# Blocks of nodes laid from the back in a two-layer graph network with routed experts

### What is the reference?

```python
def _rgcn_layer(x, W, self_w, b, src, dst, edge_type, num_nodes):      # N 2500, D 256, 8 relations, 40000 edges
    xW = jnp.einsum('ni,rio->rno', x, W)
    msg = xW[edge_type, src]
    agg = jax.ops.segment_sum(msg, dst, num_segments=num_nodes)        # dst is sorted
    return agg + x @ self_w + b
...
x = x + L2(relu(L1(_layernorm(x))))                # two such layers
h = _layernorm(x)
probs = softmax(h @ gate_w + gate_b)               # 8 experts, the best one, places by cumsum in order of the nodes
kept = pos < C                                     # C = ceil(1.25 * 2500 / 8)
x = x + (relu(buf @ w1 + b1) @ w2 + b2)[place] * (prb * kept)      # nan_to_num ahead of the last sum
```

### What does the change do?

Empty places stand ahead of the first block instead of behind the last one: block 0 has 68 nodes and all others 128, so that each block ends 7 chunks of edges sooner. Block 18's products are spread over ten chunks instead of six (other blocks: fourteen, as before). Block 18 is added, sent and gated inside the loop over chunks, ahead of the last block. A one-element Sqrt on ScalarE is put in ahead of the last batch's routing. The mask of absent nodes becomes a `max` with `away` (1 for an absent node, else -8).

```diff
-LAST = N - (NK - 1) * P
+BEFORE = NK * P - N                      # 60
-STEPS_OF = PER_BLOCK - 2
+AHEAD = BEFORE * PER_BLOCK // P          # 7
 def closes(b):
-    return CHUNKS if b == NK - 1 else (NK - 1) * PER_BLOCK + 2 if b == NK - 2 else (b + 1) * PER_BLOCK + LATE
+    return CHUNKS if b == NK - 1 else (b + 1) * PER_BLOCK - AHEAD + (LATE if b < NK - 2 else LATE - 2)
 def opens(b):
-    return (b - HELD) * PER_BLOCK + 2 * PER_BLOCK + EARLY
+    return (b - HELD) * PER_BLOCK + 2 * PER_BLOCK + EARLY - AHEAD
+def steps_of(b):
+    return PER_BLOCK - 2 if b < NK - 2 else PER_BLOCK - 6
 def w_steps_after(b, u):
-    first, slots = (closes(b) + 2, STEPS_OF) if b < NK - 2 else (closes(b) + 1, CHUNKS - closes(NK - 2) - 1)
+    first, slots = closes(b) + 2, steps_of(b)
 def finish_after(b):
-    return closes(b) + PER_BLOCK
+    return closes(b) + 2 + steps_of(b)
 def added_after(b):
-    return finish_after(b) + 2
+    return finish_after(b) + (b < NK - 2)
+def gated_after(b):
+    return added_after(b) + 1 + (b < NK - 2)
...
 # rows of a block in HBM
-            return t[b * P:b * P + rows_of(b), :]
+            return t[max(b * P - BEFORE, 0):(b + 1) * P - BEFORE, :]
...
 # scalar, layer 2
+                    if l == 1 and u == batch_at(LATE_BATCH - 1) + 18:
+                        nc.scalar.activation(other_table[:, :], ones[0:1, 0:1], ACT.Sqrt)
...
 # tensor: sum_gate and the gate of block 18
-                    if l == 1 and c == 30:
+                    if l == 1 and c == 8:
                         sum_gate()
...
+                if l == 1:
+                    gate(NK - 2)
                 for w in range(W_STEPS):
                     weight_step(S, l, NK - 1, w)
...
 # vector
-                    V.tensor_tensor(t[4], t[4], here[:, k0:k1], ALU.mult)
+                    V.tensor_tensor(t[4], t[4], away[:, k0:k1], ALU.max)
...
+                    if c == opens(NK):
+                        dve.wait_ge(S["w_done"], NK - HELD + 1)
+                        if l == 0:
+                            dve.wait_ge(S["zeroed"], NK - HELD + 2)
...
 # vector, behind the last chunk of layer 2
-                    for b in range(NK - 2, NK):
-                        add_block(S, b)
+                    add_block(S, NK - 1)
                     route_all(LATE_BATCH)
```

More of the change, by code:

```diff
@@ L55 @@
 LAST_CHUNKS = CHUNKS - (GROUPS - 1) * GROUP_CHUNKS
-WINDOW_PASSES = -(-N // WIN)
+WINDOW_PASSES = -(-NK * P // WIN)
 EXPERTS, FF = 8, 1024
@@ L128, in turned_until @@
 def turned_until(chunk):
-    return (sum(turn_after(b) <= chunk for b in range(NK)), sum(added_after(k) < chunk for k in range(NK - 2)))
+    return (sum(turn_after(b) <= chunk for b in range(NK)), sum(gated_after(k) <= chunk for k in range(NK - 1)))
 def normalised_after(k):
@@ L166, in build @@
         tri = sb("tri", [P, P])
-        here = sb("here", [P, NK])
+        away = sb("away", [P, NK])
         ones = sb("ones", [128, 128])
@@ L259, in rows_of @@
         def rows_of(b):
-            return P if b < NK - 1 else LAST
+            return slice(0 if b else BEFORE, P)
         bank = [ctx.enter_context(nc.psum_tensor(f"bank{i}", [128, 512], F32)) for i in range(8)]
@@ L339, in node_rows @@
         def node_rows(t, k0, k1):
-            return t[k0 * P:k1 * P, :].rearrange("(k p) d -> p k d", p=P)
+            return t[k0 * P - BEFORE:k1 * P - BEFORE, :].rearrange("(k p) d -> p k d", p=P)
         def block_rows(t, b):
-            return t[b * P:b * P + rows_of(b), :]
+            return t[max(b * P - BEFORE, 0):(b + 1) * P - BEFORE, :]
         block = ctx.enter_context(nc.Block())
@@ L352, in _ @@
             for i in range(4):
-                k0, k1 = 5 * i, min(5 * i + 5, NK - 1)
+                k0, k1 = max(5 * i, 1), 5 * i + 5
                 sp.dma_start(x_rows[:, k0:k1, :], node_rows(io["x"], k0, k1)).then_inc(x_in[i], 16)
             sp.wait_ge(rest_zero, 1)
-            sp.dma_start(x_rows[0:LAST, NK - 1, :], block_rows(io["x"], NK - 1)).then_inc(x_in[3], 16)
+            sp.dma_start(x_rows[rows_of(0), 0, :], block_rows(io["x"], 0)).then_inc(x_in[3], 16)
             sp.dma_start(bias_rows[0:B2_AT, :], io["L0_ffn_b1"].rearrange("e (t c) -> (e t) c", c=128))\
@@ L375, in _ @@
             for i in range(5):
-                k0, k1 = 4 * i, min(4 * i + 4, NK - 1)
+                k0, k1 = max(4 * i, 1), 4 * i + 4
                 rows_normalised(sp, 4 * i + 4)
                 sp.dma_start(node_rows(table[0], k0, k1), f_rows[:, k0:k1, :]).then_inc(L[0]["table_in"], 16)
-            sp.dma_start(block_rows(table[0], NK - 1), f_rows[0:LAST, NK - 1, :]).then_inc(L[0]["table_in"], 16)
+            sp.dma_start(block_rows(table[0], 0), f_rows[rows_of(0), 0, :]).then_inc(L[0]["table_in"], 16)
             def load_w1(e):
@@ L475, in _ @@
         def _(pool):
-            pool.memset(rows[64:128, NK - 1, :], 0.0)
+            pool.memset(rows[0:64, 0, :], 0.0)
             pool.drain().then_inc(rest_zero, 1)
@@ L481, in _ @@
             pool.memset(ones[:, :], 1.0)
-            pool.iota(token_i[:, :], pattern=[[P, NK]], base=0, channel_multiplier=1)
+            pool.iota(token_i[:, :], pattern=[[P, NK]], base=-BEFORE, channel_multiplier=1)
             pool.iota(key_iota_i[:, :], pattern=[[1, KEYS]], base=0, channel_multiplier=0)
@@ L497, in _ @@
             pool.tensor_copy(token_f[:, :], token_i[:, :])
-            at = PER_BLOCK - LATE
+            at = PER_BLOCK - LATE + AHEAD
             pool.tensor_copy(bound[:, 0, :], bound_i[:, 0, at:at + CHUNKS])
-            at = PER_BLOCK - EARLY
+            at = PER_BLOCK - EARLY + AHEAD
             pool.tensor_copy(bound[:, 1, :], bound_i[:, 0, at:at + CHUNKS])
-            at = HELD * PER_BLOCK - LATE
+            at = HELD * PER_BLOCK - LATE + AHEAD
             pool.tensor_copy(bound[:, 2, :], bound_i[:, 1, at:at + CHUNKS])
@@ L552, in _ @@
                     pool.indirect_dma_start(
-                        disp, bass.IndirectOffsetOnAxis(ap=slot_to[0:rows_of(k), k:k + 1], axis=0),
-                        rows[0:rows_of(k), k, :], None,
+                        disp, bass.IndirectOffsetOnAxis(ap=slot_to[:, k:k + 1], axis=0),
+                        rows[:, k, :], None,
                         bounds_check=EXPERTS * SLOTS - 1, oob_is_err=False).then_inc(disp_in, 16)
@@ L590, in _ @@
             for j in range(3):
-                nc.scalar.activation(edges_f[0:EDGE_ROWS, j, 1:EDGE_TILES], edges_i[0:EDGE_ROWS, j, 1:EDGE_TILES], ACT.Copy)
-                nc.scalar.activation(edges_f[:, j, 0], edges_i[:, j, 0], ACT.Copy).then_inc(edges_as_f, 1)
+                place = float(BEFORE) if j == 0 else 0.0
+                nc.scalar.activation(edges_f[0:EDGE_ROWS, j, 1:EDGE_TILES], edges_i[0:EDGE_ROWS, j, 1:EDGE_TILES], ACT.Copy,
+                                     bias=place)
+                nc.scalar.activation(edges_f[:, j, 0], edges_i[:, j, 0], ACT.Copy, bias=place).then_inc(edges_as_f, 1)
             act.wait_ge(var_ready, 1)
@@ L635, in relu_rows @@
                     act.wait_ge(S["evicted"], b + 1)
-                    act.dma_start(block_rows(table[1], b), f_rows[0:rows_of(b), b, :]).then_inc(L[1]["table_in"], 16)
+                    act.dma_start(block_rows(table[1], b), f_rows[rows_of(b), b, :]).then_inc(L[1]["table_in"], 16)
             def send_rows(b):
                 act.wait_ge(L[1]["evicted"], b + 1)
-                act.dma_start(block_rows(out, b), x_rows[0:rows_of(b), b, :]).then_inc(over_out, 16)
+                act.dma_start(block_rows(out, b), x_rows[rows_of(b), b, :]).then_inc(over_out, 16)
             def clear(S, b):
@@ L668, in route @@
                 for k in range(*BATCHES[j]):
-                    if nth or k >= NK - 2:
+                    if nth or k == NK - 1:
                         take_x(k, nth)
@@ L710, in _ @@
                                 clear(S, b)
-                    for b in range(NK - 2) if l == 1 else ():
-                        if u == finish_after(b) + 3:
+                    for b in range(NK - 1) if l == 1 else ():
+                        if u == added_after(b) + 1:
                             send_rows(b)
+                    if l == 1 and u == batch_at(LATE_BATCH - 1) + 18:
+                        nc.scalar.activation(other_table[:, :], ones[0:1, 0:1], ACT.Sqrt)
                     if l == 1 and u == 60:
                         split_w1(0)
-                    for k in range(NK - 2) if l == 1 else ():
-                        if u == added_after(k) + 1:
+                    for k in range(NK - 1) if l == 1 else ():
+                        if u == gated_after(k):
                             take_x(k)
@@ L723, in _ @@
                             exponentials(j)
-                for b in range(NK - 2, NK):
-                    if l == 0:
-                        relu_rows(S, b)
-                        clear(S, b)
+                if l == 0:
+                    relu_rows(S, NK - 1)
+                    clear(S, NK - 1)
                 if l == 1:
```

(42 more changed lines are left out.)

### What does the profiler show before the change?

How to read it: one execution, slowest core, us unless ns; L and a number is a source line. 1 busy time by engine, 2 the same in 40 slices (tenths; PEclk the granted TensorE clock), 3 DMA queues, 4 the chain that set the end, 5 groups by cost and what they waited for, 6 DMA issues and landing times.

```text
span 1017.2 us, 23496 instructions
## 1 busy us (share of the span) xinstructions
PE 883.7 (87%) x5268; PEld 779.4 (77%) x5268; DVE 591.7 (58%) x1747; ACT 220.4 (22%) x324; POOL 643.3 (63%) x687
## 2 busy tenths in 40 slices
PE   1598798988989989789899889999899968999994
PEld 1476696877867778667778778888789868999994
DVE  6745364554654545245555466666665743789996
ACT  4001021111111111200111111112121213566562
POOL 3577777777777777277777777777777751022133
PEclk9989799999999999978999879999799988999997
DMA  8434546445446443133534445444444332654640
GB/s 262 129 109 132 177 119 192 123 113 147 122 121 223 122 144 111 52 109 109 154 108 118 145 113 151 118 119 116 116 117 114 116 135 79 179 166 134 199 126 25
DMA packets 75658, 133.86 MB, mean 132 GB/s; under 512 B 19243, under 2 KB 51016, under 8 KB 75511
## 3 DMA queue, kind: packets, MB, share of 16 engines
q0 software_dynamic: 32400, 84.73, 29.1%
q1 hardware_dynamic: 35084, 40.89, 13.1%
q10 hardware_dynamic: 8027, 6.66, 2.1%
HBM read 113.10 MB, written 22.48 MB: 133 GB/s over the span
## 4 chain that ended last, share of the span: by engine, by line
PE 58%; POOL 13%; DMA 11%; issue 10%; DVE 5%; DVEq 2%; ACT 0%; SPq 0%; POOLq 0%; ACTq 0%
PE bank L842 19%; PE bank L876 17%; POOL ring L515 12%; DMA ring<-table,src_rows 10%; PE bank L1021 5%; PE bank L1022 4%; PE bank L1023 4%; PE bank L863 2%; DVE accum L1231 2%; PE bank L1017 1%; DMA rows<-in_x 1%; PE bank L865 1%; DVEq L1364 1%; PE bank L1045 1%; PE bank L854 1%
## 5 line engine op out<-in xcount | busy, mean ns | idle before, releaser
L515 POOL DMA_INDIRECT ring<-table,src_rows x608 | 577.8, 950 | 210.3 <-issue 192.0
L842 PEld LDWEIGHTS bank<-hot,ring 128*128 128x128 f32 x2432 | 361.3, 203 | 138.7 <-DMA ring<-table,src_rows 88.7
L842 PE MATMUL bank<-hot,ring 128*128 128x112 f32 x2432 | 395.1, 292 | 73.7 <-DMA ring<-table,src_rows 52.7
L1231 DVE TENSOR_TENSOR accum<-bank,accum 128x224 f32 x626 | 245.1, 391 | 346.6 <-PE bank L842 325.9
L876 PE MATMUL bank<-weights,accum 128*128 128x256 f32 x1280 | 379.6, 395 | 0.0
L876 PEld LDWEIGHTS bank<-weights,accum 128*128 128x128 f32 x1280 | 210.6, 197 | 7.3
L1227 DVE TENSOR_SCALAR hot<-key_iota,key 128x112 f32<-128x112 f32 x626 | 181.2, 292 | 0.1
L566 POOL DMA_INDIRECT out<-y_out,slot_info x32 | 35.9, 1121 | 134.4 <-DVE y_out L1446 127.4
L646 ACT ACTIVATE accum<-empty_rows 128x2048 f32<-128x2048 f32 x37 | 70.8, 1913 | 212.6 <-PE bank L876 203.7
L633 ACT ACTIVATE rows<-bank 128x256 f32<-128x256 f32 x20 | 7.7, 384 | 242.4 <-PE bank L876 228.9
L628 ACT ACTIVATE turned_rows<-bank 128x256 f32<-128x256 f32 x40 | 15.3, 383 | 146.4 <-PE bank L854 139.9
(11 more groups left out here) (177 smaller groups left out, 661.1 us busy)
## 6 DMA issues: line engine op xcount, KB each, us to landing
until_experts<-table SPq DMA_DIRECT2D x1280, 1.0 KB
until_experts<-table ACTq DMA_DIRECT2D x1024, 1.0 KB
w_raw<-in_L_ffn_w SPq DMA_DIRECT2D x16, 1024.0 KB, 7.6
ring<-table,src_rows POOLq DMA_INDIRECT x608, 3.0
dispatched<-empty_rows SPq DMA_DIRECT2D x16, 393.5 KB
weights<-in_L_gnn_W SPq DMA_DIRECT2D x4, 1024.0 KB, 7.6
slot_rows<-dispatched SPq DMA_DIRECT2D x8, 392.0 KB
slot_res<-dispatched SPq DMA_DIRECT2D x8, 392.0 KB
```

Of the source, the lines that this page charges most:

```text
L515: pool.indirect_dma_start(ring[:, q, :], None, table[l], bass.IndirectOffsetOnAxis(ap=src_rows[:, c:c + 1], axis=0),).then_inc(L[l]["slot" ...
L842: last = nc.tensor.matmul(chunk_sum[c % SUMS][:, h, :], rows_in[:, h * 128:(h + 1) * 128], hot[:, c % HOTS, :], start=True, stop=True)
L1231: return V.tensor_tensor(at, chunk_sum[u % SUMS].rearrange("c h (r n) -> c h r n", r=R), at, ALU.add)
```

### How fast was the old version?

| | |
|---|---|
| median of 3 runs | 1021.31 us (1020.65 to 1021.40) |
| profiled execution | 1018.99 us, its span 1017.2 us |
| PE busy | 883.7 us (87%) |
| POOL busy | 643.3 us (63%) |
| DVE busy | 591.7 us (58%) |
| ACT busy | 220.4 us (22%) |
| chain that ended last, by engine | PE 58%, POOL 13%, DMA 11%, issue 10%, DVE 5% |
| PE waits for the gathers' DMA (`ring`) | 52.7 us in 55 waits |

### Did it help?

New time over old: 1.0039, so close to no change.

The changed kernel took 1024.44 us (median of 9 runs, 1022.59 to 1027.78) against 1021.31 us before (9 runs). The ratio, an estimate from all the runs of both and not the quotient of the medians, is 1.0039, 95% interval 1.0026 to 1.0051: slower by 0.39%, or 4.0 us (the medians are 3.1 us apart). The profiled execution took 1024.21 us, its span 1022.5 us. The two spans are 5.3 us apart, more than the times, as the profiled execution before (1018.99 us) was faster than all nine timed ones (from 1019.85 us).

A forecast was written before the change was run, and what follows sets the result against it. GpSimd's gathers set the pace, with TensorE's lag at the last gather deciding; at layer 2's end TensorE's remaining work bounds. Gains 2.7 + 3.3 + 0.9 = 6.9 us, 1021.3 - 6.9 = 1014.4 us, range 1010.5 to 1018.0.

The forecast's parts named there:

- the term of 3.3 us for the end of layer 2: End of layer 2: closing every block seven chunks sooner moves seven to eight products into early chunks where TensorE waited; 3.3 us.
- Layer 1's 2.7 us: End of layer 1: block 18's products over ten chunks let last sum follow last gather sooner, two leave the tail; 2.7 us.
- The early table load: Routing of the last batch: the square root's table load, started only at 829.18 us, is done early; about 0.9 us goes.
- The rival to the forecast: Second layer: granted clock falls, costing TensorE 8 us there and 2 at the layer's start; about 1024.5 us; slower given 0.02.

### Why was the prediction wrong?

I predicted 1014.4 us (1010.5 to 1018.0) and a gain of 6.9 us; the kernel took 1024.44 us against 1021.31, slower by 0.39% (ratio 1.0039).

**The main cause: TensorE asks VectorE for a batch's picks too early, stands, and then runs at half clock.** Ending every block 7 to 8 chunks sooner also moved the routing of batch 2 (blocks 12 to 16) 8 chunks forward in layer 2, and with it the matmuls for the places, which wait for VectorE's picks. They stood behind chunk 307, where VectorE had the picks (done at 810.21 us) when TensorE got there (810.63). Now they stand behind chunk 299. TensorE reached them 2.09 us before the picks, and from 807 to 813 us its granted clock was 0.50 of full, 1.2 instead of 2.4 GHz: the own-term products of block 19 took 1.91 us there and 1.03 us at full clock.

Timeline of the kernel before (the picks, and the matmuls that read them), and windows of 807 to 813 us, TensorE alone, before and after:

```profile
810.01 0.20 DVE L1303 TENSOR_TENSOR picked<-e_below,tok 128x40 f32<-128x40 f32 x1
...
810.63 0.31 PE L904 MATMUL bank<-picked,tri 128*128 128x40 f32 x2
```

```profile
807.00:813.00 6.00, 6.00 (x42) 1.00 0.39 112
807.00:813.00 6.00, 6.00 (x18) 0.50 0.39 109
```

With only these matmuls put two chunks later, the kernel took 1020.07 us (ratio to the kernel before 0.9992 instead of 1.0039), so 4.8 us, give or take about 1.7, hung on their place. In that trace the wait is zero and the clock 1.00 from 804 to 816 us, where TensorE ran 79 instructions instead of 52. With the whole routing of the batch put 8 chunks later it took 1021.81 us (ratio 1.0008).

The same question costs nothing measurable earlier in the layer. For the picks of the first two batches TensorE stood 1.66 and 2.63 us in the kernel before and 1.84 and 2.09 us in the changed one; the granted clock over the 9 us around each was 0.50 and 0.59 before and 0.81 in both after. Still the two kernels are 0.3 us apart at chunk 280. What changed is that the third batch, which had no such wait, got one where TensorE had no slack left: in the kernel before it ran busy throughout from 798 to 825 us. That there is slack earlier, as TensorE also waits for gathers, is my reading; no run tested it.

Why VectorE was late: at chunk 288 it reloads its 32 offsets, during which it stands 2.5 us before the change and 2.8 after. Before, this lay ahead of the batch's routing; now it lies inside it. From the first norm step to the picks VectorE took 13.1 us before (796.96 to 810.01) and 16.8 us after (787.65 to 804.41). That is read from the two traces; no run moved the reload. The wait at the reload itself, 1.95 us, stays with the places put later (1.78 us), where the loss is gone.

How much of the 4.8 us is the wait and how much the clock wasn't settled. By the rows, as an estimate, the wait is 2.1 us and the 6 us at half clock did the work of 3, together about 5. With idle matmuls in the two waits the kernel took 1021.66 us (ratio 1.0007), but the one trace of it, of its slowest execution, still showed half clock. Each half clock looked at here stands behind a stretch in which TensorE stood (4.48 us busy of 6 in the changed kernel), but not each such stretch is followed by one: with the routing put later and block 18's gate behind, a wait of 2.77 us was followed by products at full clock (7.17 us). The Trainium skill, "TensorE: Matmul & The Clock Gate", section "What's actually happening", says that the array's clock is set by how busy it has lately been; the changed kernel's trace agrees, with 0.50 behind the waits, and so does the one with the places put later, with 1.00 where that wait is gone.

**Step that failed: the term of 3.3 us for the end of layer 2.** It said that TensorE is busy for all of 800 to 820 us, so that its own remaining work sets the end, and that products moved seven chunks forward fall where TensorE waits for gathers. Nothing was gained: the last add of layer 2 came at 825.64 us instead of 819.46. Full busy time in one window was read as a queue with nobody else in it. The same 20 us had a routing on VectorE and a meeting of the two engines, and the forecast didn't ask where the routing would stand after the change, though `batch_at` follows `added_after`. The early chunks paid nothing either: from the first add of layer 2 to that of chunk 280 the seven traces with the new layout took 345.6 to 348.0 us, the one of before, a fast execution, 344.4. Even with the meeting mended the 3.3 us don't come: with the routing put back and block 18's gate behind block 19's products, the last sums were done at 818.16 us but the last add started at 820.49, as VectorE had block 18's add, statistics and routing pieces in front, and TensorE waited 2.77 us. The products started at 820.92, against 820.40 before. So in that trace VectorE's queue comes right behind TensorE's at the end of layer 2. With block 18's add moved behind the last one on top, the wait was still 2.14 us and the time 1018.63 us, not told apart from 1018.97: that VectorE's order sets the time there isn't shown.

**Block 18's gate ahead of block 19's products was not counted.** Its matmul stands behind the loop over chunks, right ahead of those products. It puts an add on VectorE, a transpose, a copy on ScalarE and a matmul one after another in front of 7.15 us of products that need none of them: waits of 0.46 and 0.56 us in the changed kernel, and 1.20 and 1.85 us once the routing was put back. Moving it behind the products as well took the kernel from 1021.81 to 1018.97 us (ratios 1.0008 and 0.9979); moving it alone gave 1023.62 us, not told apart from the change.

**Layer 1's 2.7 us were 0.8 us.** The forecast was that spreading block 18's products over ten chunks lets the last sum follow the last gather by 4 us instead of 6.2 and takes two products out of the tail (by its own parts 3.0 us, not 2.7). The mechanism was right: the last sum followed by about 3.5 us, the last add came at 417.15 instead of 418.50 us, and block 19's rows were ready 1.4 us sooner (424.81 against 426.19). The size was off: the last gather started 1.2 us later (412.78 against 411.58), and from the store's issue to the first gather of layer 2 it took 3.7 instead of 3.2 us (425.23 to 428.94, 426.60 to 429.77); the products also stood 0.72 us for VectorE's last add. The last block now has 128 rows to store instead of 68, which may be the reason; no run tested it.

**The early table load was right,** by the two traces; no run left it out alone. The square root ran 2.0 us after the end of block 19's products instead of 2.93, about 0.9 us, as forecast. The Trainium skill, "ScalarE: Activation LUTs", section "Table sets: the hidden batching unit", gives about 2.7 us for one load and advises to batch calls by set. In these traces the load takes 1.28 us and the square root follows it at once (829.18 + 1.28, then 830.48 before the change), and the measurement decides.

**The rival to the forecast** was a fall of the granted clock that costs TensorE 8 us in the busier second layer, 1024.5 us. The time is nearly that, and half clock is part of it, but that is in part luck, as the reason given was not the one. TensorE wasn't busier, it stood and waited; and over layer 2 up to 786 us its granted clock was higher than before (0.97 against 0.93 on average from 432 to 786 us). Only behind that was it lower (0.89 against 1.00 from 786 to 831 us).

### What carries over to other kernels?

When work is moved earlier, list what is timed from it: each point where one engine asks another for a result moves along, and can land where the other has a reload or no slack; then the question is put a few steps later, not the work (here two chunks, worth 4.8 us). The same wait can be free in a stretch where the engine has slack and dear where it has none, so price it at its place. Put work that other engines must prepare, as a gate of fresh rows, behind the long run of products that doesn't need it. A window in which an engine is busy throughout doesn't show that less work on it ends sooner: look at which engine comes right behind.

### What I had not expected of the hardware

A wait of 2.09 us, behind some shorter ones, was followed by about 7 us at half clock, and waits of like length are not always followed by one. In the trace with the places two chunks later a wait of 1.78 us at 792 us was followed by none (1.00 throughout), while the changed kernel's 1.95 us at the same place was followed by a clock of 0.66 from 792 to 795. Ahead of block 19's products a wait of 2.77 us was followed by 7.17 us of products, and, with block 18's add moved behind as well, one of 2.14 us by 8.86 us for the same work. It may vary between executions too: the changed kernel's nine runs spread over 5.2 us, nine of before over 2.6, but 32 later ones of before over 4.8, so the spread doesn't show it.

The gathers' pace is not quite fixed. In all seven profiles with the blocks laid from the back, against one of before, the last gather of layer 1 started at 412.3 to 413.1 us instead of 411.58, and the mean of one was 951 to 954 ns against 950. What does it wasn't tested.
